# dt products in runs of eight by partition quarters, double scan and raw-weight tiles, nine output tiles

## The diff under test

The dt products are gathered in runs of eight, one run after every eighth unit. Block et uses the quarter et mod 4 of the 128 partitions of the bank and of the columns of the array, so each quarter accumulates four blocks; VectorE adds the four quarters into zs, from which ScalarE computes the softplus. For this the bf16 copy xpb has twelve tiles instead of six. The loads of x tiles 6 and 7 are issued ahead of the projection, those of W_in from block 6 on wait for the projection's progress, and the maximum of the scales is taken at unit 20 instead of 56. The scan tiles xs and a_s and the raw tile wraw exist twice, with a semaphore each; ScalarE's exponential of the scan comes after its third copy of the strip instead of the first, VectorE's scan after its second sum. The output tiles become nine, eight of which the W_out stage uses in turn. The DMA scratch in SBUF is set to 8192 bytes, and all tiles start 8192 bytes lower (the tiles' new offsets aren't shown).

```diff
 TR_AT = {6: 14, 7: 18, 8: 22, 9: 26, 10: 33, 11: 36, 12: 39, 13: 42, 14: 46, 15: 49, 16: 52, 17: 55}
-X_AT = {6: 2, 7: 6, 8: 10, 9: 14, 10: 21, 11: 24, 12: 27, 13: 30, 14: 34, 15: 37, 16: 40, 17: 43}
-SP_AT = {0: 34, 1: 38, 2: 53, 3: 69}
+X_AT = {8: 10, 9: 14, 10: 21, 11: 24, 12: 27, 13: 30, 14: 34, 15: 37, 16: 40, 17: 43}
+SP_AT = {0: 35, 1: 39, 2: 53, 3: 69}
+ZQ_AT = {0: 34, 1: 36, 2: 50, 3: 66}
+
+
+NXB = 12
+DT_RUN = [sorted(range(8 * r, 8 * r + 8), key=lambda u: (UNITS[u][1], UNITS[u][0]))
+          for r in range(NU // 8)]
+DT_POS = {u: 8 * r + i for r, run in enumerate(DT_RUN) for i, u in enumerate(run)}
+DT_END = [max(DT_POS[u] for u in range(NU) if UNITS[u][1] == s) + 1 for s in range(5)]
...
 NXT = 6
-NOT = 5
+NOT = 9
+NWO = 8
...
 def ys_done(k):
 
-    return 16 * (5 * (k // 3) + (1, 3, 5)[k % 3])
+    return 16 * sum((1, 2, 2)[j % 3] for j in range(k % 2, k + 1, 2))
...
-    nc = bass.Bass("TRN2", target_bir_lowering=False)
+    nc = bass.Bass("TRN2", target_bir_lowering=False, dynamic_dma_scratch_size=8192)
...
-        if et == 0 and seg >= 2:
-            TE.wait_ge(s_spz, seg - 1)
-        b = 6 + seg % 2
-        TE.matmul(ps[0:32, b * 512:b * 512 + ln], wdt_s[:, et * 32:(et + 1) * 32],
-                  xpb[u % 6][:, 0:ln], start=(et == 0), stop=(et == NE - 1)).then_inc(s_dt, 1)
+    def pe_dt(r):
+        TE.wait_ge(s_xpb, 8 * r + 8)
+        for u in DT_RUN[r]:
+            et, seg = UNITS[u]
+            ln = SEG_LEN[seg]
+            if et == 0 and seg >= 2:
+                TE.wait_ge(s_zq, seg - 1)
+            q, b = 32 * (et % 4), 6 + seg % 2
+            TE.matmul(ps[q:q + 32, b * 512:b * 512 + ln], wdt_s[:, et * 32:(et + 1) * 32],
+                      xpb[u % NXB][:, 0:ln], start=(et < 4), stop=(et >= NE - 4),
+                      tile_position=(0, q)).then_inc(s_dt, 1)
 
     def pe_unit(u):
         et, seg = UNITS[u]
...
                 if at_u == u:
                     pe_transpose(t)
-            if u >= 3:
-                pe_dt(u - 3)
+            if u > 8 and u % 8 == 1:
+                pe_dt(u // 8 - 1)
 
     def pe_gate():
...
                     inst.then_inc(s_m, 1)
-                if g == 0 and k == 0:
-                    pe_dt(NU - 3)
-                    pe_dt(NU - 2)
                 if g == 0 and k == 1:
-                    pe_dt(NU - 1)
+                    pe_dt(NU // 8 - 1)
 
     def pe_wout():
         for n in range(64):
...
 
     def act_softplus(seg):
         ln = SEG_LEN[seg]
-        b = 6 + seg % 2
-        AC.wait_ge(s_dt, SEG_END[seg] + 1)
+        AC.wait_ge(s_zq, seg + 1)
         if seg:
             AC.wait_ge(s_dta, seg)
             AC.wait_ge(s_dts, 16 * seg)
-        pz = ps[0:32, b * 512:b * 512 + ln]
+        pz = zs[:, 0:ln]
         AC.activation(out=zl[:, 0:ln], in_=pz, func=AF.Abs, bias=bdt_c[:, :])
         AC.activation(out=zr[:, 0:ln], in_=pz, func=AF.Relu,
...
             AC.activation(out=sA[:, :], in_=pair(A), func=AF.Copy).then_inc(s_cp, 1)
             if g == NG - 1:
                 act_wo(0)
-            if g in SCAN_AT:
-                k = SCAN_AT[g]
-                if k == 0:
-                    AC.wait_ge(s_nA, 1)
-                AC.wait_ge(s_asl, 32 * (k + 1))
...
             for h in range(2):
                 AC.wait_ge(s_m, 14 * g + 5 + h)
                 AC.activation(out=sB[:, h * 512:(h + 1) * 512], in_=bank(2 * A + h),
@@ -559,6 +565,13 @@
             AC.activation(out=sD[:, :], in_=pair(A), func=AF.Copy).then_inc(s_cp, 1)
             if g == 0:
                 act_softplus(4)
+            if g in SCAN_AT:
+                k = SCAN_AT[g]
+                if k == 0:
+                    AC.wait_ge(s_nA, 1)
+                AC.wait_ge(s_asl[k % 2], 32 * (k // 2 + 1))
+                AC.activation(out=a_s[k % 2][:, :], in_=a_s[k % 2][:, :], func=AF.Exp,
...
             AC.dma_start(out=r_scr[tt * P:(tt + 1) * P, q * QW:(q + 1) * QW],
-                         in_=ot[n % 4][:, :]).then_inc(s_ot[n % 4], 16)
+                         in_=ot[n % NWO][:, :]).then_inc(s_ot[n % NWO], 16)
...
     def act_down():
-        for i in range(4):
-            AC.wait_ge(s_ot[i], 16 * 16)
+        for i in range(NWO):
+            AC.wait_ge(s_ot[i], 16 * (64 // NWO))
...
         et, seg = UNITS[u]
         ln = SEG_LEN[seg]
         VE.wait_ge(s_xpe, u + 1)
-        if u >= 6:
-            VE.wait_ge(s_dt, u - 5)
-        VE.tensor_copy(out=xpb[u % 6][:, 0:ln], in_=xpr[u % 6][:, 0:ln]).then_inc(s_xpb, 1)
+        if u >= NXB:
+            VE.wait_ge(s_dt, DT_POS[u - NXB] + 1)
+        VE.tensor_copy(out=xpb[u % NXB][:, 0:ln], in_=xpr[u % 6][:, 0:ln]).then_inc(s_xpb, 1)
+
+    def dve_zq(seg):
+        ln, b = SEG_LEN[seg], 6 + seg % 2
+        VE.wait_ge(s_dt, DT_END[seg])
+        if seg:
+            VE.wait_ge(s_spz, seg)
+        vchain(VE.tensor_copy(out=zs[:, 0:ln], in_=ps[0:32, b * 512:b * 512 + ln]))
+        for q in (32, 64, 96):
+            vchain(VE.tensor_add(out=zs[:, 0:ln], in0=zs[:, 0:ln],
+                                 in1=ps[q:q + 32, b * 512:b * 512 + ln]))
+        VE.engine_nop().then_inc(s_zq, 1)
 
     def dve_dt(seg):
         ln = SEG_LEN[seg]
...
                 dve_xT(5)
-            if u == 56:
+            if u == 20:
                 dve_max()
-            if u == 64:
+            if u == 60:
                 dve_scale()
+            for seg, at_u in ZQ_AT.items():
+                if at_u == u:
+                    dve_zq(seg)
             for t, at_u in TR_AT.items():
                 if at_u - 5 == u:
                     dve_stats(t)
...
 
     def dve_wd(c):
-        VE.wait_ge(s_wraw, 16 * (c + 1))
+        wraw_c = wraw[c % 2]
+        VE.wait_ge(s_wraw[c % 2], 16 * (c // 2 + 1))
         if c:
             VE.wait_ge(s_wts, 16 * c)
-        vchain(VE.tensor_sub(out=wt[:, 0, :], in0=wraw[:, 1, :], in1=wraw[:, 0, :]))
-        VE.tensor_sub(out=wt[:, 2, :], in0=wraw[:, 3, :], in1=wraw[:, 1, :])
-        vchain(VE.tensor_sub(out=wt[:, 1, :], in0=wraw[:, 3, :], in1=wt[:, 0, :]))
-        VE.tensor_sub(out=wt[:, 3, :], in0=wraw[:, 2, :], in1=wt[:, 1, :]).then_inc(s_wt, 1)
+        vchain(VE.tensor_sub(out=wt[:, 0, :], in0=wraw_c[:, 1, :], in1=wraw_c[:, 0, :]))
+        VE.tensor_sub(out=wt[:, 2, :], in0=wraw_c[:, 3, :], in1=wraw_c[:, 1, :])
+        vchain(VE.tensor_sub(out=wt[:, 1, :], in0=wraw_c[:, 3, :], in1=wt[:, 0, :]))
+        VE.tensor_sub(out=wt[:, 3, :], in0=wraw_c[:, 2, :], in1=wt[:, 1, :]).then_inc(s_wt, 1)
 
     def dve_scan(k):
-        VE.wait_ge(s_xsl, 16 * (k + 1))
+        x, a = xs[k % 2], a_s[k % 2]
+        VE.wait_ge(s_xsl[k % 2], 16 * (k // 2 + 1))
         VE.wait_ge(s_a, k + 1)
-        vchain(VE.tensor_tensor_scan(out=xs[:, :], data0=a_s[:, :], data1=xs[:, :],
+        vchain(VE.tensor_tensor_scan(out=x[:, :], data0=a[:, :], data1=x[:, :],
                                      initial=0.0 if k % 3 == 0 else state[:, 0:1],
                                      op0=ALU.mult, op1=ALU.add))
-        vchain(VE.tensor_copy(out=state[:, :], in_=xs[:, SL - 1:SL]))
+        vchain(VE.tensor_copy(out=state[:, :], in_=x[:, SL - 1:SL]))
         VE.engine_nop().then_inc(s_scan, 1)
...
             if g == 0:
                 VE.wait_ge(s_xp, 80)
                 dve_xsum(T3, X22, X12, 1)
+                dve_zq(4)
             if g and g % 4 == 0:
                 dve_outer123(g // 4 - 1)
...
                 dve_ws12(g + 1)
             if g == 0:
                 dve_dt(4)
-            if g in SCAN_AT:
-                dve_scan(SCAN_AT[g])
             VE.wait_ge(s_m, 14 * g + 10)
             VE.wait_ge(s_cp, 4 * g + 4)
             VE.tensor_add(out=sD[:, :], in0=sD[:, :], in1=pair(2)).then_inc(s_c, 1)
             if g + 1 < NG:
                 dve_ws3(g + 1)
+            if g in SCAN_AT:
+                dve_scan(SCAN_AT[g])
             dve_wd(g)
             if g + 1 < NG:
...
             VE.wait_ge(s_at, n + 1)
             VE.wait_ge(s_xt[n % NXT], 16 * (n // NXT + 1))
-            if n >= 4:
-                VE.wait_ge(s_ot[n % 4], 16 * (n // 4))
-            VE.tensor_add(out=ot[n % 4][:, :], in0=bank(BO[n % 8]),
+            if n == 4:
+                for i in range(2):
+                    VE.wait_ge(s_ysd[i], ys_done(NS - 2 + i))
+            if n >= NWO:
+                VE.wait_ge(s_ot[n % NWO], 16 * (n // NWO))
+            VE.tensor_add(out=ot[n % NWO][:, :], in0=bank(BO[n % 8]),
                           in1=xt[n % NXT][:, :]).then_inc(s_r, 1)
             if n == 8:
                 dve_outer4(15)
...
         o = outs_before(qi, k, t)
         if qi in OUT_Q:
-            if o < 4:
-                VE.wait_ge(s_ot[o], 16 * 16)
-            elif o == 4:
+            if o < NWO:
+                VE.wait_ge(s_ot[o], 16 * (64 // NWO))
+            elif o == NWO:
                 VE.wait_ge(s_so[1], 16 * 16)
             else:
                 VE.wait_ge(s_oy[o % NOT], 16 * (o // NOT))
...
         GP.wait_ge(s_scan, k + 1)
```

(48 more changed lines are left out.)

## The program it belongs to

```python
x = L0_attn_x                                   # (4, 4096, 2048)
xn = (x - mean) / sqrt(var + 1e-5)              # over the last axis
# attention part: a decaying scan
xp = einsum('btd,ed->bte', xn, W_in)            # 2048 x 2048
dt = softplus(einsum('btd,hd->bth', xp, W_dt) + b_dt)   # 32 heads
a  = exp(dt[..., None] * -exp(log_A))           # 32 heads of 64
ys_t = a_t * ys_(t-1) + xp_t                    # scan over time
y  = einsum('btd,ed->bte', ys, W_out)
# FFN part, int8 weights
gate = silu((xn @ w_gate) * s_gate)             # 2048 -> 8192
up   = (xn @ w_up) * s_up
f    = ((gate * up) @ w_down) * s_down          # 8192 -> 2048
return x + y + f
```

## Where the time went without the edit

| what | before |
|---|---|
| time, median of 3 runs | 2862.62 us |
| lowest of them | 2859.26 us |
| span of the profiled execution, slowest core (core 0) | 2867.7 us |
| spans of the eight cores | 2825.4 to 2867.7 us |
| TensorE matmul busy | 2770.2 us, 97% |
| VectorE busy | 1523.6 us, 53% |
| ScalarE busy | 695.5 us, 24% |
| DMA, mean over the span | 199 GB/s |
| gated stage, start and end by the chain | 339 to about 1948 us |

### Its profile

How to read it: one execution, slowest core, us unless ns; L and a number is a source line. 1 busy time by engine, 2 the same in 40 slices (tenths; PEclk the granted TensorE clock), 3 DMA queues, 4 the chain that set the end, 5 groups by cost and what they waited for, 6 DMA issues and landing times.

```text
span 2867.7 us, 35645 instructions; the slowest of 8 cores (2825.4 to 2867.7 us)
## 1 busy us (share of the span) xinstructions
PE 2770.2 (97%) x12976; PEld 1259.5 (44%) x12976; DVE 1523.6 (53%) x1767; ACT 695.5 (24%) x810; POOL 109.2 (4%) x209
## 2 busy tenths in 40 slices
PE   5999999998999999999999999998999989999898
PEld 3544444443444444444444444443444434444344
DVE  3332456665665666666666666651223435434575
ACT  3343233333333333333333333310000100000000
POOL 1000000000000000000000000000000000000000
PEclk8999999999999999999999999999999999999999
DMA  9642158567787765657475646679956786678895
GB/s 205 191 152 84 56 115 187 172 177 195 190 187 194 179 201 132 198 167 187 138 199 160 199 137 194 176 238 302 290 158 218 269 289 243 221 273 262 284 339 193
DMA packets 281547, 570.29 MB, mean 199 GB/s; under 512 B 17664, under 2 KB 196128, under 8 KB 253600
## 3 DMA queue, kind: packets, MB, share of 16 engines
q1 hardware_dynamic: 223632, 358.14, 43.6%
q0 software_dynamic: 29520, 151.14, 17.4%
q10 hardware_dynamic: 28224, 58.73, 6.2%
HBM read 341.29 MB, written 205.82 MB: 191 GB/s over the span
## 4 chain that ended last, share of the span: by engine, by line
PE 84%; DMA 9%; DVE 4%; issue 2%; SPq 1%; ACT 1%; DVEq 0%; POOL 0%; ACTq 0%; POOLq 0%
PE ps L368 48%; PE ps L445 10%; PE ps L452 10%; PE ps L304 9%; PE ps L399 5%; DMA y_out<-ot 3%; DMA xt<-x_full 2%; DMA wraw<-wd 1%; DMA t_scr<-wt 1%; DMA f_scr<-FB 1%; PE ps L290 1%; SPq L1102 1%; DMA ys_scr<-xs 1%; PE ps L279 0%; DVE FB L859 0%
## 5 line engine op out<-in xcount | busy, mean ns | idle before, releaser
L368 PE MATMUL ps<-T,wop 128*128 128x512 f16 x2048 | 459.3, 383 | 21.0 <-ACT sA L544 21.0
L368 PE MATMUL ps<-X,wr 128*128 128x512 f16 x2048 | 452.7, 379 | 0.0
L368 PE MATMUL ps<-X,wop 128*128 128x512 f16 x2048 | 452.5, 379 | 0.0
L445 PE MATMUL ps<-Wb,F 128*128 128x512 f16 x1568 | 350.9, 382 | 21.6 <-DVE vB L947 17.3
L452 PE MATMUL ps<-Wb,F 128*128 128x512 f16 x1568 | 348.4, 381 | 0.0
L368 PEld LDWEIGHTS ps<-T,wop 128*128 128x128 f16 x2048 | 201.4, 99 | 269.3 <-issue 33.1
L368 PEld LDWEIGHTS ps<-X,wop 128*128 128x128 f16 x2048 | 200.4, 98 | 241.6
L368 PEld LDWEIGHTS ps<-X,wr 128*128 128x128 f16 x2048 | 200.3, 98 | 241.8 <-issue 0.7
L445 PEld LDWEIGHTS ps<-Wb,F 128*128 128x128 f16 x1568 | 153.5, 98 | 210.2 <-issue 28.2
L399 PE MATMUL ps<-wo,ysT 128*128 128x512 bf16 x1024 | 225.4, 384 | 15.2 <-DVE ot L871 15.2
L452 PEld LDWEIGHTS ps<-Wb,F 128*128 128x128 f16 x1568 | 154.1, 98 | 187.0 <-issue 3.8
(11 more groups left out here) (108 smaller groups left out, 2225.2 us busy)
## 6 DMA issues: line engine op xcount, KB each, us to landing
F<-f_scr SPq DMA_DIRECT2D x98, 1024.0 KB, 6.9
wr<-wgu POOLq DMA_DIRECT2D x64, 1024.0 KB, 7.8
f_scr<-FB SPq DMA_DIRECT2D x64, 896.0 KB, 9.0
f_scr<-SO SPq DMA_DIRECT2D x48, 896.0 KB, 11.3
t_scr<-wt SPq DMA_DIRECT2D x64, 512.0 KB, 9.2
Wb<-t_scr POOLq DMA_DIRECT2D x16, 2048.0 KB, 12.6
Wb<-wd POOLq DMA_DIRECT2D x12, 2048.0 KB, 12.0
xb<-x_full SPq DMA_DIRECT2D x18, 1024.0 KB, 7.7
```

What stands on the lines that cost most here:

```text
L368: inst = TE.matmul(bank(2 * pb + h), lhs[:, kt, :], rhs[:, kt, h * 512:(h + 1) * 512], start=bool(first) and kt == 0, stop=(kt == 7), skip ...
L445: inst = TE.matmul(bank(base + t), F_b[2 * p % 4][:, kt, t * P:(t + 1) * P], W[:, kt, :], start=fresh and kt == 0, stop=False, skip_group_ ...
```

## Expected

TensorE was taken to set the time in nearly all of the span. Savings of 24 (dt products), 20 (gated stage) and 16 us (down projection) sum to 60, so 2862.6 - 60 = 2803 us, range 2778 to 2832 us.

## Measured

The kernel needs nearly the same time, 0.44% less.

The median of the kernel after is 2853.9 us, that of the kernel before, run beside it, 2866.0 us (16 runs each); the ratio is 0.9956, with a 95% interval of 0.994 to 0.9972. That is about 12 us; I had forecast 60. In some runs the cores of one die or of both run at a lower granted clock and take some per cent longer; such runs are left out of all times given here.

What follows compares the result with a forecast made beforehand.

Steps and rivals of the forecast that it cites:

- The dt products: Projection: gathering 80 single dt products, 0.42 us each, into ten runs of eight with quarters side by side saves 24 us.
- The gated stage: Gated stage: doubled scan and raw-weight tiles remove TensorE's waits for ScalarE's copy, traced to SyncE's queue; saves 20 us.
- W_out: Entry into W_out: stays DMA bound, so nothing was counted for it.
- The down projection: Down projection: TensorE waits for VectorE, which waits for an output tile's store; nine tiles instead of five recover 16 us.
- The way slower that I named: GpSimd's weight loads arrive late (half DMA scratch, paced loads): 2 us in each of 64 strips, 2930 us.

## Review

### Why the prediction was right in one term and wrong in three

**The main cause.** I forecast 60 us and got 12 because only the first of three terms was paid. The dt products gave their 24 us. In the gated stage and in the down projection each wait that the change took away had another DMA right behind it that lasted as long, and in W_out the eight output tiles, which I had counted as nothing, cost 7 us. In the down projection the wait for a store of the output (y_out) became a wait for a load of the W_out result (r_scr): with those loads left out the stage took 688.2 us instead of 710.9, on every core. The waits of the gated stage come from the FFN stores: with each cut from 896 to 128 KB the stage took 1548.5 us instead of 1574.5, and W_out 220.9 instead of 238.2. The kernel before with the dt products alone in runs of eight had a ratio of 0.9902 to it, the whole change 0.9956.

**The dt products: right.** The sum said that one dt product between wide matmuls costs 0.42 us and that a run of eight would cost 0.63 us if the four quarters stream side by side; it took 24 us. A run cost 0.54 us, its eight products took 0.62 us where 8 x 0.216 = 1.73 us would be the serial time, and the front became 25.8 us shorter. 2.6 us of these belong to the other edits of the front, since with the dt runs alone it was 23.2 us shorter. The Trainium skill, in TensorEngine Tiling (Array Packing), section Key Properties, says that different tiles can work in parallel and that a change of the tiling mode drains TensorE. The trace agrees with the first by these 0.62 us. No run times the drain by itself; a product alone between wide ones cost 0.42 us, of which 0.216 us are its streaming, and a run of eight adds 0.11 us to the 2 x 0.216 us of its streaming four at a time.

**The gated stage: wrong, no gain where I took 20 us.** The step that failed reads "Doubled scan and raw-weight tiles remove that": the waits of TensorE behind the FFN stores. I had followed the chain back to what SyncE's queue stood for, and stopped there, without asking what the transfer then met. The profile of the whole change has 1574.5 us against 1567.5 before; two other kernels with the same gated stage (one with four output tiles in W_out, one without the loads of r_scr) had 1567.1 and 1572.4 us. In every fourth strip SyncE's queue issues five FFN stores of 896 KB, 4.5 MB beside the 1 MB load of the gate weights. Before, the scan's store held one of these stores back, and it then landed in 8.40 us; after, it was issued without that wait and took 16.64 us, behind two other FFN stores, the wt store and the loads of the raw and scan tiles. That is one store on each of two cores, and the median FFN store took little longer; but VectorE's waits for the FFN stores were 25 us per core before and after (18.7 + 6.2 and 18.0 + 7.2), so the earlier issue took nothing off them. The doubled raw tile moved VectorE's wait for the raw load, 15.7 us per core, to the store of the still single wt tile, 7.3 to 17.3 us in the three profiles. With that store put ahead of two FFN stores in the queue, and the doubled tiles kept, the wait fell to 0.2 us and the stage to 1559.8 us. I had also passed over the later place of the exponential and the scan in the strip: with both put back the stage took 1565.3 us. How much of that is the place isn't settled, because kernels with the same gated stage differ by 7 us from one profiled execution to another; over the runs the mean of the cores was about 6 us shorter. The term was too large in size as well: with small FFN stores the stage loses nothing, and it was then 19 us shorter than before, so 20 us would have been the whole loss in the mean of the cores. The Trainium skill (DMA: Bandwidth & Descriptors, section Rules for kernel authors) says that spreading transfers over several issuing engines brings no bandwidth, as all run on the same 16 DMA engines. No run here compares issuing engines; the DMA share of 0.71 to 0.81 on the slowest core from 400 to 1000 us shows how full they were.

**W_out: +8 us where I counted nothing.** I had called the entry "DMA bound" and for that reason left the eight output tiles out of the sum. With four tiles in turn the stage took 231.0 us instead of 238.2. With eight, VectorE is no longer held by its own stores (46 us per core with four tiles, none with eight) and waits for the loads of the residual instead (78 us per core instead of 47); the longest of these loads took 42.4 us in the mean of the cores, with four tiles 34.2. That more r_scr stores in flight at the entry make the loads late is the likely reason; the run shows what eight tiles cost and not each transfer's share. A stage that DMA bounds can still lose by an edit that issues transfers earlier into its fullest moment.

**The down projection: wrong, -0.8 us where I took -16.** The step was "Nine tiles instead of five should recover 16". It had the right wait and missed the next in the same loop: VectorE needs a free output tile and a loaded tile of the W_out result. The stores were five deep, the loads six deep, and both take about 40 us there (36.85 and 40.87 us). Nine output tiles removed 53.7 us of waits for stores on the slowest core before, and the loads gave back 52.5 us on the slowest core after. The size I had read for the stage (26 us lost, with the fall of the clock) was about right: 23 us came back when the loads were left out.

**The way slower that I named did not come.** It was that with half the DMA scratch and paced loads the gate weights would arrive late in every strip. With the halved scratch and the dt runs alone, the gated stage took 1564.2 us, not longer than the 1567.5 before. VectorE does wait more for the gate weights with the whole change (8.5 us per core instead of 0.7), yet with small FFN stores it waited 74.5 us per core for them and TensorE lost nothing by it.

**The metric.** The profiled execution of after lies 5.7 us above the mean of its 16 runs (2836.3 against 2830.6 us in the mean of the cores), that of before 2.4 us below its mean (2847.8 against 2850.2, over ten later runs of it), so a part of the +7 in the gated stage is chance. Over these runs the mean of the cores fell by 19.6 us, and the median of the slowest core by 11.7 (2865.6 to 2853.9). The distance from the fastest to the slowest core grew from 30 to 44 us, and the metric counts the slowest.

### What to carry to other kernels

When the wait that ends last is for a free or a loaded tile of a ring (tiles used in turn), list all rings of that loop with their depth and the time of their transfers, and count only the difference to the next one. Here nine output tiles instead of five, beside six tiles for the loads, took 0.8 us off the stage; whether more load tiles would have paid was not tried. When a wait is in a DMA queue, ask what the transfer meets once it is issued earlier. Here it met a burst, that is, many large transfers issued together; the order in the queue and fewer bytes paid, and second tiles alone did not. Narrow matmuls between wide ones are worth gathering even when few: eighty of them in ten runs of eight made the front 23 us shorter.

### What the runs showed of the hardware

- Four products of 32 weight columns, each with 128 partitions of its own moving data, stream side by side: eight of 512 columns took 0.62 us. One such product alone between wide ones cost 0.42 us.
- In the runs of the kernel after, mostly one core of each pair (0 and 1, 2 and 3, and so on) is slower than its partner, for instance 2835.7 against 2797.5 and 2812.6 against 2840.6 us; in the run with small FFN stores the pairs still differ, by up to 13 us, but in the down projection alone. Which of the two is slower changes from run to run. Why the partners part was not tried.
- A wait of VectorE for a DMA can grow from 8.5 to 74.5 us per core and cost TensorE nothing.
- With the wt store ahead of two FFN stores in the same queue, VectorE's waits for it fell from 7.3 to 17.3 us per core (three profiles) to 0.2, with the same bytes moved.
